# Attention scores of a chunk over all 16 array positions in one stretch, with one signal

## The edit

All 128 score matmuls of a chunk are issued where the first two blocks stood, group by group and batch by batch, with the four row positions innermost. One signal follows the last of them, in place of one signal for each block. The third and fourth blocks' places in the iteration fall away, and the waits on the signal count chunks in place of blocks.

```diff
-            def scores(blocks):
-                for i in blocks:
-                    f = slice(32 * i, 32 * i + 32)
-                    for g in range(NG):
-                        for b in range(GB):
+            def scores(groups_of):
+                for g in groups_of:
+                    for b in range(GB):
+                        c = g * GB + b
+                        for i in range(NI):
+                            f = slice(32 * i, 32 * i + 32)
                             mm = pe.matmul(so[32 * b:32 * b + 32, i, g * P:(g + 1) * P],
-                                           qt[f, (g * GB + b) * S:(g * GB + b + 1) * S],
-                                           kx[f, g * GB + b, :, :].rearrange("p h s -> p (h s)"),
+                                           qt[f, c * S:(c + 1) * S],
+                                           kx[f, c, :, :].rearrange("p h s -> p (h s)"),
                                            start=True, stop=True, tile_position=(32 * i, 32 * b))
-                    mm.then_inc(sem["s_mm"], 1)
+                return mm
...
                     hold(pe, "held_pe")
-                    scores(range(0, 2))
+                    scores(range(NG)).then_inc(sem["s_mm"], 1)
...
-                if j is not None:
-                    scores(range(2, 3))
                 if m is not None:
                     wait(pe, "hn2", NG * (m + 1))
...
                     mm.then_inc(sem["tr2"], 1)
-                if j is not None:
-                    scores(range(3, NI))
...
-                    wait(act, "s_mm", NI * n)
+                    wait(act, "s_mm", n)
...
-                    wait(dve, "s_mm", NI * j + i + 1)
+                    wait(dve, "s_mm", j + 1)
```

## The computation

```python
x = x + ffn0(cond0(x, cond_8))            # LoRA mix, then a scaled fp8 product
z = cond1(x, cond_8)                      # a weight matrix mixed for each batch
hn = layernorm(z)
q, k, v = split_heads(hn @ wq + bq), split_heads(hn @ wk + bk), split_heads(hn @ wv + bv)
scores = einsum('bhqd,bhkd->bhqk', q, k) / sqrt(8)     # 16 heads, 32 x 32 for each batch
o = einsum('bhqk,bhkd->bhqd', softmax(scores), v)
z = z + merge_heads(o) @ wo + bo
return x + z + expert_of_argmax(layernorm(z))
```

## Where the time went without the edit

| | before |
|---|---|
| time, median of 3 runs | 388.81 us |
| profiled execution, its own time | 386.51 us |
| span of the profiled execution | 384.7 us |
| granted TensorE clock, mean | 0.829 |
| TensorE busy (matmul) | 286.0 us, 74% |
| VectorE busy | 237.2 us, 62% |
| ScalarE busy | 188.7 us, 49% |
| GpSimd busy | 211.2 us, 55% |
| score matmuls, line 541, busy | 36.7 us, x1024 |
| reductions over scores, line 872, busy; idle before them | 21.5 us, x32; 4.4 us, all until scores |
| chain that ended last | PE 39%, DVE 26%, issue 14%, ACT 7%, POOL 7% |

### One profiled run, no edit

The page is one execution under the profiler, slowest core; times in us unless marked ns, Lnnn a source line. Parts: engine busy times, 40 slices in busy tenths (PEclk is TensorE's granted clock), DMA queues, the critical chain, the costliest instruction groups (busy, mean ns, idle before and its releaser), DMA issues.

```text
span 384.7 us, 10775 instructions
## 1 busy us (share of the span) xinstructions
PE 286.0 (74%) x3547; PEld 215.6 (56%) x3548; DVE 237.2 (62%) x588; ACT 188.7 (49%) x406; POOL 211.2 (55%) x275
## 2 busy tenths in 40 slices
PE   3787958798797787797785975752306999999980
PEld 1444633573573564573664654531206998998980
DVE  2732585876896896787895873785330554655640
ACT  1346556566566474566474354420103565656640
POOL 2351362474666665575575354255131798989881
PEclk9896989978989988879988557555555999999997
DMA  7066100001101001101001001001063232333210
GB/s 259 5 243 277 31 3 27 4 0 43 44 3 54 29 0 55 41 0 44 15 3 55 2 2 57 3 2 55 0 165 83 61 97 88 103 91 95 90 52 1
DMA packets 11745, 21.91 MB, mean 57 GB/s; under 512 B 2476, under 2 KB 8624, under 8 KB 11456
## 3 DMA queue, kind: packets, MB, share of 16 engines
q1 hardware_dynamic: 8352, 14.63, 11.5%
q0 software_dynamic: 2784, 6.32, 4.9%
q10 hardware_dynamic: 576, 0.53, 0.5%
HBM read 13.97 MB, written 7.95 MB: 57 GB/s over the span
## 4 chain that ended last, share of the span: by engine, by line
PE 39%; DVE 26%; issue 14%; ACT 7%; POOL 7%; DMA 3%; DVEq 1%; SPq 0%; POOLq 0%; ACTq 0%
PE so L316 10%; PE d L325 8%; POOL rs L1013 4%; DVE pt L890 4%; DVE acc L883 3%; PE d L579 3%; DVE bn L825 3%; PE d L531 3%; DVE mx L872 2%; PE so L541 2%; PE d L681 2%; ACT rows L746 1%; DVE xp L919 1%; DVE o_t L911 1%; ACT kx L783 1%
## 5 line engine op out<-in xcount | busy, mean ns | idle before, releaser
L1073 POOL DMA_INDIRECT routed<-rows,slot x32 | 32.0, 1001 | 38.5 <-issue 19.5
L316 PE MATMUL so<-xt,w1s 128*128 128x128 f32 x312 | 43.6, 285 | 4.6 <-ACT mid L364 3.5
L477 POOL DMA_INDIRECT out<-ob,id_u x39 | 39.1, 1002 | 14.2 <-PE d L308 8.0
L719 ACT ACTIVATE pr<-pr 128x512 f32<-128x512 f32 x32 | 20.1, 627 | 53.3 <-DVE pr L876 53.3
L357 ACT ACTIVATE xt<-d,pack_sb 128x128 f32<-128x128 f32 x39 | 17.8, 457 | 52.1 <-PE d L308 52.1
L316 PEld LDWEIGHTS so<-xt,w1s 128*128 128x128 f32 x312 | 39.5, 199 | 6.1 <-ACT mid L364 3.8
L325 PE MATMUL d<-pack_sb,mid 128*128 x312 | 42.4, 280 | 0.3 <-issue 0.3
L531 PE MATMUL d<-ybd,pack_sb 128*128 128x256 f32 x128 | 41.0, 479 | 0.1
L325 PEld LDWEIGHTS d<-pack_sb,mid 128*128 128x128 f32 x312 | 38.5, 194 | 0.8 <-issue 0.7
L541 PE MATMUL so<-kx,qt 32*32 32x128 f32 x1024 | 36.7, 319 | 0.0
L531 PEld LDWEIGHTS d<-ybd,pack_sb 128*128 128x128 f32 x128 | 29.8, 244 | 9.6 <-issue 3.4
(11 more groups left out here) (144 smaller groups left out, 611.6 us busy)
## 6 DMA issues: line engine op xcount, KB each, us to landing
rin<-routed SPq DMA_DIRECT2D x39, 128.5 KB
pack_sb<-pack SPq DMA_DIRECT2D x1, 4624.0 KB, 13.9
xb<-x_t SPq DMA_DIRECT2D x8, 256.0 KB, 3.1
pack_sb<-pack SPq DMA_DIRECT2D x1, 1096.0 KB, 5.9
routed<-pad SPq DMA_DIRECT2D x5, 128.5 KB, 4.2
out<-ob,id_u POOLq DMA_INDIRECT x39
pack_sb<-pack SPq DMA_DIRECT2D x1, 574.5 KB, 7.0
routed<-pad ACTq DMA_DIRECT2D x4, 128.5 KB, 3.9
```

The costliest lines, as they stand in the source:

```text
L316: mm = pe.matmul(so[:, 2 * (k // 3) + u % 2, (k % 3) * P:(k % 3 + 1) * P], w1s[u][:, k * P:(k + 1) * P], xt[u % 2][:, :], start=True, stop ...
L477: pool.indirect_dma_start(out, bass.IndirectOffsetOnAxis(id_u[u][:, 0:1], 0), ob[u][:, :], None, bounds_check=N_TOK - 1, oob_is_err=False) ...
L719: act.activation(pr[:, i, :], pr[:, i, :], ACT.Exp, scale=float(D) ** -0.5).then_inc(sem["sexp"], 1)
L1073: pool.indirect_dma_start(routed, bass.IndirectOffsetOnAxis(slot[:, g:g + 1], 0), rows[:, g, :], None).then_inc(sem["scattered"], 16)
```

## Expected

The prediction took VectorE to set the pace where the change acts: nothing gained in steady chunks, +0.6 us in the first chunk, -2.15 in the last, so 388.8 - 1.5 = 387.3 us, range 383 to 392.

## Timing with the edit

The edit cost 0.92% of the run time.

The changed kernel takes 389.81 us against 387.01 us, medians of 26 runs each; the ratio is 1.0092 with a 95% interval of 1.0054 to 1.0130. It is slower by about 0.9%, and the forecast gain of 1.5 us did not come. The ratios in this document go by undisturbed executions alone, so they can differ from the quotient of the medians, most where few executions are left: further down 1.018 stands beside medians whose quotient is 1.004. The profiled execution of the changed kernel took 386.31 us, 3.5 us less than its median, so this one trace shows where time moves but not the whole loss.

The account below looks back on a forecast made before the run.

Parts of the forecast that it names:

- the forecast gain of 1.5 us: Whole kernel: first chunk's added 0.6 us and last chunk's saved 2.15 us, together about -1.5 us, from 388.8 to 387.3.
- in the steady chunks nothing of it reaches the end: Steady chunks: about 2.5 us of TensorE freed per chunk saves no time, as TensorE next waits for normalized rows and VectorE's transposes.
- The pace of the scores: Score matmuls of a steady chunk: all 128 take 1.6 us with some loss, in place of 4.06, without delaying the first reduction.
- The feared slower case: Steady-chunk scores: row positions might not overlap, 128 take 3.1 us, total about 396 us; slower by over 2%: chance 0.09.
- The first chunk: First chunk's first reduction: waiting for 128 scores instead of the first 32 adds about 0.6 us to its 2.25 us wait.
- The last chunk: Last chunk's fourth block of scores: issued early they are done in time, so a wait of 2.15 us goes.
- The sum: Whole kernel: +0.6 us in the first chunk and -2.15 in the last give about -1.5 us, so 387.3 us.

## Review

### Why the prediction was wrong

The main cause of the slowdown is where TensorE's granted clock is low. The late score stretches filled a part of TensorE's waits. Once they are moved to the start of the chunk, TensorE stands still 23.1 us instead of 12.3 at three waits in five steady chunks (18.7 in a second trace of the changed kernel), and the low clock moves into the second half of a chunk, from VectorE's attention transposes to the scaling of attention output that ends the chunk: the mean granted clock there was 0.928 before and 0.865 and 0.817 in the changed kernel's two traces. From 2.5 us after the transposes to the scaling, three of five steady chunks ran at the full clock before, none of ten in the changed kernel. In the five of these ten that were partly at the half level right behind the transposes, the chain that ends last goes through the values, the transposes of the normalized rows and the key product, which it passed by in all five chunks before. Moving the scores early alone, with the old order and all four signals, took 391.43 us against 389.76 (ratio 1.018, 1.0061 to 1.0298). Issuing useless repeated matmuls in both emptied places brought the changed kernel from 390.96 to 386.17 us on one chip, and to a ratio of 1.0007 to the kernel before on another.

- **What failed: "in the steady chunks nothing of it reaches the end".** The prediction put at nothing what happens when TensorE is freed of about 2.5 us of scores per steady chunk, because TensorE waits next for other engines. Those waits were read rightly, but not what longer waiting does to the clock: over all eleven traces, the 23 steady chunks with the full clock from 2.5 to 8 us after the start of the attention transposes need 5.84 us (median) from there to the key activations, and the 32 with a lower clock 7.18 us, 1.3 us more. Up to the scaling, it is 14.03 us in the 7 chunks that had the full clock throughout and 15.13 us in the 20 with the low clock early (nine traces; two with a standstill of another kind are left out). Where the low clock came later in the chunk, the query product took 2.08 us in place of 1.12; the 16 chunks with it there alone took 15.44 us up to the scaling. It was overlooked, too, that the last block of scores lay on the chain in two of five steady chunks before, 1.86 us each at the half clock; that the change takes it off is a gain, and the low clock outweighed it.
- **The pace of the scores was right.** 1.6 us was estimated for all of them, 1.90 us was measured (4.06 before), and the first reduction in the steady chunks waits for nothing (0.39 and 0.62 us in the last two chunks, behind them). The feared slower case, 3.1 us, is near what the old block order takes in one stretch (3.09 us in the first chunk of the kernel that only moved the scores, 2.76 in its steady ones); no run shows a part of the new order in the loss. The Trainium skill, "TensorE: Matmul & The Clock Gate", Part 3, says that matmuls on different 32x32 tiles of the array run concurrently; the trace agrees, with 1.90 us where the three old stretches took 4.06.
- **The first chunk was undersized.** The delay of the first reduction was put at 0.6 us and was 1.73 us: the reduction waits for all of the chunk's scores, and TensorE stopped for 0.67 us within the stretch, for nothing that the profile shows.
- **The last chunk was right.** 2.15 us were forecast, 24.21 - 21.99 = 2.2 us came.
- **The sum.** The first and the last chunk together give 1.7 - 2.2 = -0.5 us, not -1.5, and the ratio of 1.0092 is 3.6 us of loss, so about 4 us more were lost elsewhere. Where they lie, single traces show only in part. The profiled pair differs by 0.2 us in all: the five steady chunks took 141.99 us before and 142.34 after, and two of the five before were hit by the low clock as well (second halves of 16.64 and 16.34 us); the sixth to the eighth scaling took 3.3 us less, and the stretch behind, with the experts, 1.0 us more. A second trace of the changed kernel, of a slower execution, loses 3.6 us in the steady chunks (145.57), 4.1 up to the first scaling and 1.0 behind the eighth. That the emptied places cost as much as is missing is seen from the repeated matmuls, which gave back 4.8 us. That 389.81 us lies in the stated range of 383 to 392 speaks for no step of the sum: 26 executions of the kernel before alone spread from 380.81 to 393.13.

In the kernel before, too, the time of an execution goes with the clock, though not strictly: of 19 on one chip the one with a mean granted clock of 0.843 took 382.72 us, the one with 0.815 took 392.11 us, and one with 0.826 took 392.69 us. The Trainium skill, "TensorE: Matmul & The Clock Gate", section "What's actually happening", says that the monitor that sets the clock runs freely and does not start with the kernel, so that the place where the clock changes differs from run to run; the spread of these executions fits that, and no run here isolates it. The section "Why this matters for your kernels" says that idle gaps between bursts of matmuls, if long enough, drop the clock to half. By that rule the emptied places can make the kernel slower, as happened; it doesn't tell which of the waits, here up to 3.0 us each, is the one.

What stays open: why the low clock strikes one chunk in the middle and the next at its end, whether each of the two emptied places would do alone, and whether the later signals that came with the repeated matmuls had a share in the gain: with both places filled and the signal of the second layer's product z left where the change has it, the ratio was 1.0038 (0.9987 to 1.0088), clear neither of the kernel before nor of the change. Nor is it known why the stretch with the experts took 1.0 us more in both traces of the changed kernel. The first place alone, filled with the output product issued once more, gave nothing (ratio 1.0089), since TensorE's waits then moved to the next place (20.9 us); the second alone, filled with a repeated mix of weights, is uncertain (1.0139, interval 0.9993 to 1.0286).

### What to carry to other kernels

Work that an engine does while it waits can be worth its place: before gathering TensorE's small stretches into one, add up how long it will stand still afterwards, and look at the granted clock and at the matmuls that come next on the path. The order over all 16 positions and the place of the scores are two changes; the first saves TensorE time, the second decides where the clock falls. The mean clock of a whole execution does not compare two kernels (0.845 with the first place filled alone, which was slower than before at 0.826, medians of their runs on one chip; and 0.892 over the steady chunks in both traces of the change itself): take it in the stretch that the path goes through.

### What the runs showed of the hardware that was not expected

More TensorE work can make a kernel faster: 386.17 us with, 390.96 us without the repeated matmuls, on one chip, ten executions each.

A low TensorE clock cost no time in the half of a chunk where VectorE is busy about 10.9 of 13.2 us: five such halves took 66.35 to 66.87 us in nine traces, at mean granted clocks from 0.851 to 0.974.

Repeated instructions can also cost time in another way. With the second layer's product z issued three times and the mix of weights twice, TensorE stood still before the first matmul of the loop's next turn (timeline of that kernel, then its page's row of the instruction queue: packets, MB, share):

```profile
130.44 2.04 PE L564 MATMUL d<-xb,pack_sb 128*128 128x512 f32 x2 [4.93 <-issue]
```

```profile
q8 instruction: 31, 0.51, 0.6%
```

The kernel before moves 20 packets and 0.33 MB on that queue. With z issued twice alone it was 30 packets and 0.49 MB, and TensorE stood still 2.6 and 1.8 us without a releaser in front of the first matmuls of an iteration. It isn't the number of instructions alone: the kernel with z and the mix issued twice has 11266 in its trace and 21 packets, the one with z twice 11218 and 30. That the loop's turn waits for code would fit these rows, but no run here isolates it.
